# The GRU slot in another order of products, sums and edge blocks; experts' weights loaded and split in reading order

### What is the reference?

```python
xn = _layernorm(x)
# gnn (the cell): sum of messages per node, then a GRU
msg = h[edge_src] + relvectors[edge_rel]
red = segment_sum(msg, edge_dst)
gi = red @ w_ih.T + b_ih ; gh = h @ w_hh.T + b_hh
r = sigmoid(i_r + h_r); z = sigmoid(i_z + h_z); n = tanh(i_n + r * h_n)
gnn = (1.0 - z) * n + z * h
x = x + gnn + mix(xn)                       # mix: linear attention and a feed-forward
# experts: 8 of them, all computed for each node, 256 wide, three layers each
w = softmax(feat @ Wr + br)
h = relu(bn(einsum('bfd,edh->bfeh', x, W1) + b1))
h = relu(bn(einsum('bfeh,ehk->bfek', h, W2) + b2))
y = einsum('bfeh,ehd->bfed', h, Wo) + bo
x = x + einsum('bfed,fe->bfd', y, w)
```

### Which lines change?

In the GRU slot TensorE computes the second block's hidden-new product right after segment 1 (it stood between segments 2 and 3), and the products of the relation vectors, cut out of `messages`, stand between segments 2 and 3. VectorE adds x, the mixer's result and the shift at the start of the slot, adds the turned-back cell output ahead of the first blend, and has the second block's candidate ahead of segment 2 and its blend ahead of segment 3. ScalarE computes tanh of the second block before its update gate. In the experts phase the weights are loaded and split in the order in which TensorE reads them (by a diagonal over layer and expert) instead of expert by expert; six are split ahead, the other ones three at a time behind ScalarE's and VectorE's work of each expert of the first group; the first loads are issued before the small ones, and TensorE's first transposes and first layer no longer wait for `prep`.

```diff
 # GRU, TensorE
@@ def messages(n):
+                def relations(n, after=False):
                     for b in range(KT):
                         ins = pe.matmul(p_red[:, b, :], rel[:, b * P:(b + 1) * P], relT[:, :],
                                         start=False, stop=True, skip_group_check=True)
+                        if after and b == 0:
+                            ins.then_inc(super_done, 1)
                     ins.then_inc(red_mm, 1)
@@ def slot(g, u, i):
                     if present(g, 1):
                         segment(super_c(i, u, 1))
-                    reset_gate(g, u, 1, after=present(g, 1))
+                    hidden_new(g, u, 1, after=present(g, 1))
+                    reset_gate(g, u, 1)
                     input_new(g, u, 1)
                     if not final(g):
                         counts(g + 1, g)
...
                         messages(g + 1)
                     if present(g, 2):
                         segment(super_c(i, u, 2))
-                    hidden_new(g, u, 1, after=present(g, 2))
+                    if not final(g):
+                        relations(g + 1, after=present(g, 2))
                     if present(g, 3):
                         segment(super_c(i, u, 3))
 # GRU, ScalarE
                     reset_value(g, 1)
                     if not final(g):
                         turned_counts(g + 1)
+                    new_value(g, 1)
                     update_value(g, 1)
                     if not final(g):
                         high_r(g + 1)
-                    new_value(g, 1)
 # GRU, VectorE
                 def slot(g, u, i):
+                    if not zeroth(g):
+                        dve.wait_ge(mid_in, 32 * g)
+                        add_mix(g - 1)
                     candidate(g, 0)
                     segment(g, u, i, 0)
                     segment(g, u, i, 1)
+                    if not zeroth(g):
+                        add_gru(g - 1)
                     blend(g, u, 0)
-                    if not zeroth(g):
-                        dve.wait_ge(mid_in, 32 * g)
-                        add_mix(g - 1)
-                        add_gru(g - 1)
                     if not final(g):
                         low_x(g + 1, 1 - u)
+                    candidate(g, 1)
                     segment(g, u, i, 2)
+                    blend(g, u, 1)
                     segment(g, u, i, 3)
                     if not final(g):
                         low_r(g + 1)
-                    candidate(g, 1)
-                    blend(g, u, 1)
 # experts
+        order = [(l, step - l) for step in range(NE + LAYERS - 1) for l in range(LAYERS)
+                 if 0 <= step - l < NE]
+        place = {le: n for n, le in enumerate(order)}
         n_w = LAYERS * NE
-        EARLY = 2
+        FIRST = 6
@@ sync
+                load_weights(0)
+                for t, src in ((bn[:, :, :, :], a["bn_cols"]),
...
+                load_weights(1)
                 sp.wait_ge(zeroed, 1)
...
-                for n in range(n_w):
-                    wait(sp, w_low, n - 3)
...
+                load_weights(2)
+                load_weights(3)
+                sp.dma_start(x3[1][:, :, :], rows(d["all"], 1)).then_inc(x_in[1], 16)
+                for n in range(4, n_w):
+                    sp.wait_ge(w_low, n - 3)
+                    load_weights(n)
@@ tensor
-                        pe.wait_ge(w_low, LAYERS * e + l + 1)
+                        pe.wait_ge(w_low, place[l, e] + 1)
...
-                pe.wait_ge(prep, 2)
                 turn(0, 0)
                 pe.wait_ge(f_low, KT)
                 layer1(0, 0, 0)
+                pe.wait_ge(prep, 2)
                 route(0, 0)
@@ scalar (vector alike, with low_weights)
+                high_weights(0)
+                high_weights(1)
                 take_f(0, 0)
...
+                high_weights(2)
+                act.wait_ge(prep, 1)
                 layer(0, 0, 0)
+                high_weights(3)
...
                     for e in range(NE):
-                        if isinstance(g, int) and g == 0 and e + EARLY < NE:
-                            high_weights(e + EARLY)
                         if e < NE - 2:
                             layer(0, g, e + 2, tiles)
...
+                        if isinstance(g, int) and g == 0:
+                            for n in range(FIRST + LAYERS * e, min(n_w, FIRST + LAYERS * (e + 1))):
+                                high_weights(n)
@@ vector
+                low_weights(0)
+                low_f(0, 0)
+                dve.wait_ge(c_in, 48)
                 b_, g_, be, mean, var = (bn[:, c, :, :] for c in range(5))
...
-                for e in range(EARLY):
-                    low_weights(e)
+                low_weights(1)
                 dve.wait_ge(wr_high, 1)
```

More of the change, by code:

```diff
@@ L1361, in _ @@
                 messages(0)
+                relations(0)
                 pe.wait_ge(w_split, 2)
@@ L1396, in _ @@
                     messages(n)
+                    relations(n)
                     for b in range(KT):
@@ L1716, in experts_phase @@
         raw_in = [m.sem(f"raw_in{r}") for r in range(4)]
-        c_in = m.sem("c_in")
+        c_in, b_in = m.sem("c_in"), m.sem("b_in")
         w_high, w_low, wr_high, prep = (m.sem(n) for n in ("w_high", "w_low", "wr_high", "prep"))
@@ L1738, in _, with load_weights @@
                 sp.dma_start(x3[0][:, :, :], rows(d["all"], 0)).then_inc(x_in[0], 16)
+                def load_weights(n):
+                    l, e = order[n]
+                    sp.dma_start(raw[n % 4][:, :, :], a["w_experts"][l, e]).then_inc(raw_in[n % 4], 16)
+                load_weights(0)
+                for t, src in ((bn[:, :, :, :], a["bn_cols"]),
+                               (wr[:, :, :], a["w_router"].rearrange("(k p) n -> p k n", p=P)),
+                               (br[:, :], a["b_router"].partition_broadcast(P))):
+                    sp.dma_start(t, src).then_inc(c_in, 16)
+                load_weights(1)
                 sp.wait_ge(zeroed, 1)
-                for t, src in ((wr[:, :, :], a["w_router"].rearrange("(k p) n -> p k n", p=P)),
-                               (br[:, :], a["b_router"].partition_broadcast(P)),
-                               (bo_raw[0:NE, :], a["b_out"]),
+                for t, src in ((bo_raw[0:NE, :], a["b_out"]),
                                (bo_raw[32:32 + NE, :], a["b_out"]),
-                               (bo_raw[64:64 + NE, :], a["b_out"]),
-                               (bn[:, :, :, :], a["bn_cols"])):
-                    sp.dma_start(t, src).then_inc(c_in, 16)
-                for n in range(n_w):
-                    wait(sp, w_low, n - 3)
[L1749 to L1752, removed]
+                               (bo_raw[64:64 + NE, :], a["b_out"])):
+                    sp.dma_start(t, src).then_inc(b_in, 16)
+                load_weights(2)
[4 more added lines that the diff above has]
+                    load_weights(n)
                 def group(g, u, i, more):
@@ L1889, in _, with high_weights @@
             def _(act):
[L1890 to L1900, removed]
-                for e in range(EARLY):
-                    high_weights(e)
+                def high_weights(n):
+                    l, e = order[n]
+                    act.wait_ge(raw_in[n % 4], 16 * (n // 4 + 1))
+                    act.activation(hi[l][e][:, :, :], raw[n % 4][:, :, :], ACT.Copy).then_inc(w_high, 1)
                 def take_f(g, u):
@@ L1933, in layer @@
                         ins.then_inc(h_act[l], 1)
-                act.wait_ge(prep, 2)
+                high_weights(0)
+                high_weights(1)
                 take_f(0, 0)
+                act.wait_ge(c_in, 48)
+                act.wait_ge(b_in, 48)
+                act.wait_ge(zeroed, 1)
+                act.activation(wr2[:, :, 0:NE], wr[:, :, :], ACT.Copy)
+                act.activation(bo3[:, :], bo_raw[:, :], ACT.Copy).then_inc(wr_high, 1)
+                high_weights(2)
+                act.wait_ge(prep, 1)
                 layer(0, 0, 0)
+                high_weights(3)
                 exponent(0, 0)
                 layer(0, 0, 1)
+                high_weights(4)
                 take_gates(0)
                 layer(1, 0, 0)
+                high_weights(5)
                 def group(g, u, i, more):
@@ L1974, in _, with low_weights, low_f @@
                 norm(0, 0, 0)
-                dve.wait_ge(c_in, 96)
+                def low_weights(n):
+                    l, e = order[n]
+                    dve.wait_ge(w_high, n + 1)
+                    dve.tensor_tensor(lo[l][e][:, :, :], raw[n % 4][:, :, :],
+                                      hi[l][e][:, :, :].bitcast(F32), ALU.subtract).then_inc(w_low, 1)
+                def low_f(g, u):
+                    for k in range(KT):
+                        dve.wait_ge(f_high, KT * g + k + 1)
+                        dve.tensor_tensor(f_lo[u][:, k, :], p_f[:, k, :], f_hi[u][:, k, :].bitcast(F32),
```

(14 more changed lines are left out.)

### What does the profiler show before the change?

How to read it: one execution, slowest core, us unless ns; L and a number is a source line. 1 busy time by engine, 2 the same in 40 slices (tenths; PEclk the granted TensorE clock), 3 DMA queues, 4 the chain that set the end, 5 groups by cost and what they waited for, 6 DMA issues and landing times. The chain is left out here.

```text
span 4591.8 us, 76230 instructions
## 1 busy us (share of the span) xinstructions
PE 4103.5 (89%) x21992; PEld 3200.5 (70%) x21993; DVE 2702.8 (59%) x6307; ACT 1962.3 (43%) x3094; POOL 1634.7 (36%) x1570
## 2 busy tenths in 40 slices
PE   0798899999999999788888876999999999999999
PEld 0455566666766666566666655888888888888888
DVE  8555456556556566455655545566565665656565
ACT  5443222222222222222222224666666666666666
POOL 2555577777777777445444400000000000000000
PEclk9999899999999999899999987999999999999999
DMA  7665344444444443344433322000000000000000
GB/s 246 205 195 183 104 131 134 127 132 127 128 129 124 124 132 113 108 129 124 127 120 119 115 74 70 19 10 19 10 19 19 10 19 10 19 19 10 19 10 17
DMA packets 249668, 407.95 MB, mean 89 GB/s; under 512 B 42424, under 2 KB 185056, under 8 KB 249440
## 3 DMA queue, kind: packets, MB, share of 16 engines
q0 software_dynamic: 75072, 205.10, 15.2%
q1 hardware_dynamic: 171520, 195.75, 13.1%
q10 hardware_dynamic: 2848, 4.19, 0.3%
HBM read 326.00 MB, written 78.91 MB: 88 GB/s over the span
## 5 line engine op out<-in xcount | busy, mean ns | idle before, releaser
L564 POOL DMA_INDIRECT mix_msg<-xn_pairs,mix_edge_b x1000 | 1030.2, 1030 | 353.5 <-issue 325.7
L2052 DVE TENSOR_TENSOR moe_act_lo<-moe_act,moe_act_hi 128x512 fp32r<-128x512 f32 (+1 forms) x800 | 540.1, 682 | 558.7 <-ACT moe_act_hi L1930 556.2
L1930 ACT ACTIVATE moe_act<-moe_ps_h,moe_shift,moe_scale 128x512 f32<-128x512 f32 (+1 forms) x800 | 619.3, 774 | 433.6 <-PE moe_ps_h L1772 376.8
L1930 ACT ACTIVATE moe_act_hi<-moe_ps_h,moe_shift,moe_scale 128x512 fp32r<-128x512 f32 (+1 forms) x800 | 611.6, 765 | 0.0
L1257 POOL DMA_INDIRECT gru_msg<-xn_pairs,gru_edge x364 | 381.3, 1048 | 420.3 <-PE gru_ps_gate L1323 155.9
L1772 PE MATMUL moe_ps_y<-moe_w_hi,moe_act_hi 128*128 128x256 f32 x1568 | 440.5, 281 | 5.4 <-DVE moe_x L2058 2.6
L1772 PE MATMUL moe_ps_y<-moe_w_lo,moe_act_hi 128*128 128x256 f32 x1568 | 437.9, 279 | 0.0
L1772 PE MATMUL moe_ps_y<-moe_w_hi,moe_act_lo 128*128 128x256 f32 x1568 | 437.4, 279 | 0.0
L598 PE MATMUL mix_ps_seg<-mix_msg,mix_hot 128*128 128x272 f16 x1428 | 344.3, 282 | 66.6 <-DVE mix_hot L945 47.8
L2065 DVE SCALAR_TENSOR_TENSOR moe_x<-moe_ps_y,moe_gate,moe_x 128x256 f32<-128x256 f32 x784 | 325.3, 476 | 130.4 <-PE moe_ps_y L1772 130.4
L1772 PE MATMUL moe_ps_h<-moe_f_hi,moe_w_hi 128*128 128x512 f32 (+1 forms) x800 | 325.1, 406 | 39.4 <-DVE moe_w_lo L1994 21.0
(11 more groups left out here) (236 smaller groups left out, 7822.9 us busy)
## 6 DMA issues: line engine op xcount, KB each, us to landing
mix_msg<-xn_pairs,mix_edge_b POOLq DMA_INDIRECT x1000
xn_turned<-mix_xT SPq DMA_DIRECT2D x26, 512.0 KB, 3.7
mix_xT<-xn_turned SPq DMA_DIRECT2D x26, 512.0 KB
mix_xn<-xn_rows SPq DMA_DIRECT2D x25, 512.0 KB, 4.3
gru_xT<-xn_turned SPq DMA_DIRECT2D x25, 512.0 KB, 3.5
gru_raw<-in_x SPq DMA_DIRECT2D x25, 512.0 KB, 3.8
gru_raw<-mid_rows SPq DMA_DIRECT2D x25, 512.0 KB, 4.9
all_rows<-gru_raw SPq DMA_DIRECT2D x25, 512.0 KB, 3.0
```

The source lines that it names most:

```text
L564: pool.indirect_dma_start(msg[c.ring][:, k, 0:2 * D], None, d["pairs"], bass.IndirectOffsetOnAxis(edge[c.u][:, c.q, 0, k:k + 1], 0)).then_ ...
L1930: ins = act.activation(t[:, b, 0:tiles * P], p_h[l][b][:, 0:tiles * P], ACT.Relu, scale=scale[:, l, c:c + 1], bias=shift[:, l, c:c + 1])
L2052: dve.tensor_tensor(act_lo[l][e % 2][:, b, 0:tiles * P], act_f[l][:, b, 0:tiles * P], act_hi[l][e % 2][:, b, 0:tiles * P].bitcast(F32), AL ...
```

### How fast was the old version?

| | |
|---|---|
| time, median of 3 (lowest to highest) | 4588.48 us (4580.8 to 4596.12) |
| the profiled execution: its own time, its span | 4593.59 us, 4591.8 us |
| TensorE matmuls busy (share of the span) | 4103.5 us (89%) |
| VectorE, ScalarE, GpSimd busy | 2702.8 (59%), 1962.3 (43%), 1634.7 us (36%) |
| granted TensorE clock over the span | 0.971 |
| stores of finished GRU groups, `all_rows<-gru_raw` L1222 | 23, issued from 1950.8 to 2703.3 us |
| stretch 2200 to 2300 us (GRU) | TensorE busy 84.35, VectorE 59.51 us, granted clock 0.97 |
| stretch 2300 to 2400 us (GRU) | TensorE busy 85.04, VectorE 58.68 us, granted clock 0.93 |
| stretch 2400 to 2500 us (GRU) | TensorE busy 83.75, VectorE 56.34 us, granted clock 0.91 |
| stretch 2720 to 2800 us (end of GRU, start of experts) | TensorE busy 40.81 us, granted clock 0.70 |
| stretch 2800 to 2900 us (experts, first group) | TensorE busy 81.33 us, granted clock 0.90 |
| stretch 2900 to 3000 us (experts) | TensorE busy 99.58 us, granted clock 1.00 |

### What happened to the run time?

The edit saved 3.5% of the run time.

The changed kernel takes 4429.35 us (4422.98 to 4436.85), against 4589.13 us for the kernel before in the same comparison: ratio 0.9653, 95% interval 0.9631 to 0.9675, or 160 us less.

A forecast was written before the change was run, and what follows sets the result against it. TensorE was taken to bound both touched phases, waiting mostly on VectorE's program order. From 4588 us, 99 us in the GRU slots and 30 us in the experts come off: 4459, rounded to 4460 us, range 4400 to 4530 us.

The forecast's parts named there:

- Both GRU waits vanish, 4.3 us a slot: GRU slot: TensorE's waits for the second candidate (hidden-new product) and for the cell-output sum (`counts`) both go, 4.3 us a slot.
- The clock gives back 1 us a slot: GRU slot: with the stalls gone, TensorE runs less at the slow clock, about 1 us more saved a slot.
- a mean clock of 0.91 to 0.97 costs up to 2 us a slot: GRU slot: the size put on the slow clock's cost before the change, up to 2 us a slot.
- New waits of 0.8 us a slot: GRU slot: reset gate may wait for `low_r`, segment 3 for its one-hot behind a blend; 0.8 us set against the gain.
- A gain of 4.5 us in each of 22 slots, 99 us: GRU phase: waits and clock saved, less new waits, net 4.5 us a slot over 22 slots, 99 us.
- 30 us in the experts: Experts phase: total gain from earlier transposes, fewer waits for split weights and regained clock, less an idle allowance: 30 us.
- the earlier start: Experts phase: transposes start when the norm ends, at 2771.2 instead of 2780.3 us, 9 us sooner.
- split weights and clock: Experts phase: most of the 21.0 us waiting for split weights goes; with some clock regained, 25 us.
- The allowance of 4 us: Experts phase: 4 us more idle time allowed at the first split, set against the gain.
- The way to the other side: GRU slots: VectorE's new order, itself a chain, loses 6 us in each of 23, experts give 10 us: 4617 us; slower 0.03.

### Why was the prediction right, and by how much it was short?

The forecast was 4460 us, within 4400 to 4530 us; measured were 4429.35 us. The main cause of the measured 160 us: in every GRU slot TensorE, which sets the time there, no longer waits twice for VectorE. The hidden-new product (49.9 us of waits in 22 slots) and the turning of the relation counts (43.1 us) were held up by the order of the programs; with the same work reordered both waits are zero, and 22 slots took 634.7 instead of 752.5 us. For the second wait VectorE's order alone was enough: with only the two additions moved that make a group's finished rows (x with the mixer's result, and the cell output) the wait was gone, and the kernel took 4534.64 us, 55.7 us less. The first wait left with a reordering of TensorE, VectorE and ScalarE together, and no run says which part of it was needed. With the GRU half of the change alone the kernel took 4468.64 us against 4590.3 us, 121.7 us less; with the experts' half alone 4552.33 us, 38.0 us less. Together they make the 159.8 us of the whole.

Point by point, of what was forecast:

- **Both GRU waits vanish, 4.3 us a slot: right.** They held 93.0 us in 22 slots, 4.2 us each, and are not in the list after.
- **The clock gives back 1 us a slot: right in kind, and near in size.** Summed over stretches of half a microsecond, the time lost to the slow clock between the first and the last store was 42.7 us before and 17.1 us after, 25.6 us less or 1.2 us a slot. (In the kernel with the experts' half alone, whose GRU phase is that of before, it was 37.5 us, so some 5 us are scatter.) The forecast also said that a mean clock of 0.91 to 0.97 costs up to 2 us a slot; 2 us is the mean of it, and 0.91 costs 3.1 of 34.2 us. TensorE's busy time fell by more than the clock gave back, 36.2 us. By an estimate some 7 us of the rest is the pipeline emptying at each of 44 stalls: matmuls of 512 columns start 0.23 us apart, but the last one ahead of a stall counts as busy for its 0.39 us (for a segment's matmuls 0.11 and 0.27 us), 0.16 us each time. Six matmuls fewer in the stretch are 1.4 us. A stall costs more than its idle time, 1.6 us a slot here beside 3.7 us of idle time saved.
- **New waits of 0.8 us a slot: too many.** The reset gate never waited for the low part of the message sums. The one-hot wait did grow, from 17.8 to 27.6 us, 0.45 us a slot. The growth sits where it was expected, at segment 3 behind the second blend (timeline below). It cost more than its idle time: each of the eight waits there, 1.8 to 1.9 us long, has a slow spell of the clock beside it, and these eight spells are the 17.1 us that the clock still costs.
- **A gain of 4.5 us in each of 22 slots, 99 us: the count was short.** 23 stores have 22 intervals between them, but the phase has 24 slots, and the stretches ahead of the first and behind the last store were left out of the sum. The phase as a whole became 126.4 us shorter against 117.8 us between the stores. This miscount took 9 us from the 99 us forecast; a larger return in busy time (1.6 against 1 us a slot) and smaller new waits (0.45 against 0.8 us) make up the other 19 us.
- **30 us in the experts: 34.9 us in the two traces, 38 us with that half alone.** The forecast was 9 us for the earlier start, 25 us for split weights and clock, less 4 us for more idle time at the first split. The transposes start 9.0 us sooner after the store. The waits for split weights fell from 21.0 to 2.0 us, and the slow clock in the first 130 us cost 10.8 us of TensorE's work before and 2.9 us after: 9.0 + 19.0 + 7.9 = 35.9 us, against 34.9 measured. The allowance of 4 us was not used, and that is the term that was wrong.
- **A thing the forecast took for granted, and that is not so: that each wait is cured by its own part of the change.** With the two additions left in their old place and the rest of the GRU change made, the kernel took 4490.24 us, and the wait of the relation counts fell by itself from 43.1 to 12.9 us: 1.4 us a slot, as much as the 1.4 us of TensorE's own work that had moved ahead of it. Moved alone, the additions save 55.7 us; on top of the rest they save 21.6 us (4490.24 to 4468.64 us). That this did not harm the total is luck of the case: both parts were made. The other misses (too few slots counted, new waits set too high, the return in busy time too low, an allowance not used) all erred to one side and make the 31 us by which the forecast fell short.
- **The way to the other side, a VectorE chain that loses 6 us a slot (4617 us), did not come.** VectorE is busy for 430.6 of 634.7 us in these slots, and it feeds TensorE late for one-hot matrices only: 9 times at segment 1, as before the change, 8 times at segment 3 and once elsewhere (0.65 us), 27.6 us in all.

The place where it grew, in the timeline after: segment 3 of a slot waits for a one-hot matrix that stands behind the last operation of the blend (L1634):

```profile
2317.71 0.69 DVE L1634 TENSOR_TENSOR gru_gT<-gru_gT,gru_raw 128x512 f32<-128x512 f32 x1
...
2318.45 0.74 DVE L1549 SCALAR_TENSOR_TENSOR gru_hot<-gru_edge,keep_base,keep_iota 128x512 int32 x1
...
2319.42 0.41 PE L1283 MATMUL gru_ps_seg<-gru_msg,gru_hot 128*128 128x272 f16 x1 [1.93 <-DVE gru_hot L1549]
```

And the wait that was there before and stayed, at segment 1 behind the turning back (L1358):

```profile
2331.85 1.04 PE L1358 MATMUL gru_ps_px<-keep_ident,gru_gT 128*128 128x128 f32 x8
2334.17 0.29 PE L1283 MATMUL gru_ps_seg<-gru_msg,gru_hot 128*128 128x272 f16 x1 [1.29 <-DVE gru_hot L1549]
```

### What carries over to other kernels?

Where the busiest engine waits for another one that is itself only 58% busy, look at what stands ahead of the awaited operation in that engine's program, and whether it could stand behind; both waits here left with a change of order alone. Price a stall at its idle time and what follows it (here 44% more: 36.2 us of busy time beside 81.6 us of idle time), also a stall that the change brings in, and price parts of a reordering together, since independent work put ahead of one wait also covers the next. Count repetitions from the loop, and not from the marks that the trace happens to show.

### What did the runs show of the hardware?

TensorE's clock fell around stalls that lasted only some 2 us. One of them before the change (length, busy us of PE, PEld, DVE, ACT, POOL, granted clock, DMA share, GB/s):

```profile
2302.00:2303.00 1.00, 0.00 (x0) 0.00 (x0) 1.00 (x2) 0.00 (x0) 0.92 (x1) 1.00 0.42 131
2303.00:2304.00 1.00, 0.05 (x1) 0.05 (x1) 0.97 (x3) 0.00 (x0) 0.78 (x1) 1.00 0.32 78
2304.00:2305.00 1.00, 1.00 (x3) 0.86 (x4) 0.62 (x1) 0.35 (x1) 0.17 (x1) 0.64 0.31 90
2305.00:2306.00 1.00, 1.00 (x4) 0.71 (x4) 0.59 (x1) 0.38 (x1) 0.74 (x1) 0.50 0.42 115
2306.00:2307.00 1.00, 1.00 (x4) 0.81 (x3) 0.93 (x3) 0.00 (x0) 0.69 (x2) 0.50 0.14 29
2307.00:2308.00 1.00, 1.00 (x5) 0.77 (x4) 0.55 (x1) 0.00 (x0) 0.69 (x2) 0.66 0.35 107
2308.00:2309.00 1.00, 1.00 (x6) 0.82 (x5) 0.00 (x0) 0.00 (x0) 0.90 (x1) 1.00 0.75 152
```

Here the clock was 1.00 (2.4 GHz) while TensorE stood idle, fell to 0.50 (1.2 GHz) once it worked again, and came back within 4 us; the spell cost 0.36 + 0.50 + 0.50 + 0.34 = 1.7 us at full speed. The Trainium skill, TensorE: Matmul & The Clock Gate, section "HAM oscillation — how this bites in real kernels", counts the extra time as the slow time multiplied by (1 - 1.2/2.4); the trace agrees, as the matmuls start 0.43 us apart at 0.50 and 0.23 us apart at 1.00, so that 0.47 of the slow time is extra:

```profile
2305.56 0.63 PE L1323 MATMUL gru_ps_gate<-gru_x_lo,gru_w_hi 128*128 128x512 f32 x1
2305.99 0.63 PE L1323 MATMUL gru_ps_gate<-gru_x_hi,gru_w_lo 128*128 128x512 f32 x1
...
2308.63 0.39 PE L1323 MATMUL gru_ps_gate<-gru_r_lo,gru_w_hi 128*128 128x512 f32 x1
2308.86 0.39 PE L1323 MATMUL gru_ps_gate<-gru_r_hi,gru_w_lo 128*128 128x512 f32 x1
```

The longest stall that the change leaves has a spell too, but there the clock fell ahead of the work. After the change, at the wait of 1.93 us that ends at 2319.42 us:

```profile
2318.00:2319.00 1.00, 0.00 (x0) 0.00 (x0) 1.00 (x3) 0.69 (x2) 0.70 (x2) 1.00 0.00 0
2319.00:2320.00 1.00, 0.58 (x3) 0.43 (x4) 0.55 (x2) 0.00 (x0) 1.00 (x1) 0.55 0.45 131
2320.00:2321.00 1.00, 1.00 (x7) 0.67 (x5) 0.51 (x1) 0.00 (x0) 0.69 (x2) 0.50 0.21 53
...
2319.00:2319.10 0.10, 0.00 (x0) 0.00 (x0) 0.10 (x1) 0.00 (x0) 0.10 (x1) 1.00 0.00 0
2319.10:2319.20 0.10, 0.00 (x0) 0.00 (x0) 0.10 (x2) 0.00 (x0) 0.10 (x1) 0.51 0.00 0
```

The clock was at half from 2319.1 us on, 0.3 us before TensorE worked again. Over all spells of the GRU phase, before and after the change, the fall came between 1.6 us ahead of the end of a stall and 1.5 us behind it.

Not every such stall has a spell behind it: in the run with only the additions moved, the stall around 2304 us shows 1.00 throughout, and the next one of its kind, around 2335 us, is followed by three microseconds at 0.50. Counted between the first and the last store: before the change 22 spells at 44 stalls of the two kinds (most of them 2.0 to 2.9 us long), after it 8 spells at the eight stalls of segment 3 (1.8 to 1.9 us), and with only the additions moved 12 spells at 22 stalls. Some spells were twice as long, so that a spell cost 1.7 or 3.4 us. None stood at the nine stalls of 1.3 us at segment 1, before or after. What decides between them was not tried.
